# Thirty-four row gathers ahead of the scatters, thirteen between them

### What does this kernel compute?

```python
logits = jnp.einsum('btc,ec->bte', x, router_w)
top_vals, top_idx = jax.lax.top_k(logits, TOP_K)
gates = jax.nn.sigmoid(top_vals)
...
w_full = jnp.zeros((N, E), dtype=x.dtype).at[jnp.arange(N)[:, None], sel].add(gw)
gu = jnp.einsum('nc,ech->neh', xf, gate_up_w)
gate, up = jnp.split(gu, 2, axis=-1)
h = jax.nn.silu(gate) * up
out_all = jnp.einsum('neh,ehc->nec', h, down_w)
moe = jnp.einsum('ne,nec->nc', w_full, out_all).reshape(Bb, Tt, C)
sg = jnp.einsum('btc,sc->bts', x, shared_gate_w)
su = jnp.einsum('btc,sc->bts', x, shared_up_w)
shared = jnp.einsum('bts,cs->btc', jax.nn.silu(sg) * su, shared_down_w)
return moe + shared
```

### What was edited?

Before, all 47 gathers were issued ahead of the first scatter, with a wait before every second one from the ninth on. Now 34 are issued ahead, with a wait before each one that follows a shared addition and before every second one that follows a gate function; the other 13 are issued one behind every second scatter, from the first on.

```diff
+        AHEAD = 34
...
-                for s in range(TILES):
-                    if s >= ROWS_SEM and s % 2 == 0:
-                        c, i = divmod((s - ROWS_SEM) // 2, QT + HT)
-                        if i < QT:
-                            pool.wait_ge(y_read, c * QT + i + 1)
-                        else:
-                            pool.wait_ge(sg_done, min((c + 1) * HT + i - QT + 2, LATE * HT))
+                for s in range(AHEAD):
+                    c, i = divmod(max(s - ROWS_SEM, 0), QT + 2 * (HT - 1))
+                    if s >= ROWS_SEM and i < QT:
+                        pool.wait_ge(y_read, c * QT + i + 1)
+                    elif i >= QT and i % 2 == 0 and c < LATE - 1:
+                        pool.wait_ge(sg_done, (c + 1) * HT + 2 + (i - QT) // 2)
                     rows(s)
                 pool.wait_ge(rows_out, 16 * B)
                 for s in range(TILES):
...
                                             compute_op=ALU.add).then_inc(sum_out[s % NY], 16)
+                    if s % 2 == 0 and AHEAD + s // 2 < TILES:
+                        rows(AHEAD + s // 2)
```

### What did one profiled run look like?

The page is one execution under the profiler, slowest core; times in us unless marked ns, Lnnn a source line. Parts: engine busy times, 40 slices in busy tenths (PEclk is TensorE's granted clock), DMA queues, the critical chain, the costliest instruction groups (busy, mean ns, idle before and its releaser), DMA issues. The chain is left out here.

```text
span 1367.3 us, 19214 instructions
## 1 busy us (share of the span) xinstructions
PE 1251.6 (92%) x6164; PEld 612.7 (45%) x6164; DVE 871.5 (64%) x1998; ACT 710.2 (52%) x1290; POOL 522.4 (38%) x731
## 2 busy tenths in 40 slices
PE   6899989989999999999999999998899888999997
PEld 4232332323243324354454454454243334579996
DVE  4889789788878886458657557558768623322221
ACT  2246455556545655546546546546666552126664
POOL 4454251153303411227227227124513123575545
PEclk8799999999999999999999999999999999999998
DMA  8573422313440332132132132132523000894331
GB/s 245 147 248 86 139 70 79 112 60 120 137 131 25 108 94 70 39 108 75 43 100 80 42 97 85 46 88 86 133 88 83 11 16 17 308 293 52 38 37 13
DMA packets 113220, 131.58 MB, mean 96 GB/s; under 512 B 17018, under 2 KB 93306, under 8 KB 112868
## 3 DMA queue, kind: packets, MB, share of 16 engines
q1 hardware_dynamic: 102867, 119.91, 29.2%
q0 software_dynamic: 10256, 10.45, 4.4%
HBM read 83.25 MB, written 48.40 MB: 96 GB/s over the span
## 5 line engine op out<-in xcount | busy, mean ns | idle before, releaser
L1287 DVE TENSOR_REDUCE Mx<-bank 128x1 f32<-128x512 f32 x512 | 338.4, 684 | 204.6 <-PE bank L1021 202.5
L903 ACT ACTIVATE prob<-bank 128x512 f32<-128x512 f32 x576 | 332.3, 594 | 255.2 <-PE bank L1047 253.6
L1047 PE MATMUL bank<-QS,KS 99*128 99x512 bf16 x768 | 296.9, 388 | 36.2 <-ACT prob L903 18.9
L1021 PE MATMUL bank<-KS,QS 96*128 96x512 bf16 x768 | 298.4, 390 | 14.1 <-DVE Mx L1284 7.2
L1060 PE MATMUL bank<-prob,V 128*17 128x512 f32 x1536 | 206.1, 609 | 0.7 <-ACT prob L903 0.7
L903 ACT ACTIVATE prob<-prob 128x512 f32<-128x512 f32 x192 | 120.9, 630 | 158.3 <-DVE prob L1298 157.4
L1047 PEld LDWEIGHTS bank<-QS,KS 99*128 99x128 bf16 x768 | 74.9, 98 | 230.6 <-ACT prob L903 130.6
L1021 PEld LDWEIGHTS bank<-KS,QS 96*128 96x128 bf16 x768 | 76.2, 99 | 124.1 <-issue 48.3
L1284 DVE CUSTOM_DVE_ANT_0 bank<-bank,ff_h 128x512 f32<-128x512 f32 x128 | 87.8, 695 | 20.6 <-PE bank L1021 20.0
L740 POOL TENSOR_SCALAR parts<-rest 128x512 bf16<-128x512 f32 x47 | 29.3, 622 | 185.5 <-DVE rest L1247 184.9
L1594 POOL DMA_INDIRECT out<-yt,home x47 | 73.1, 1556 | 58.2 <-SPq L1551 40.4
(11 more groups left out here) (183 smaller groups left out, 1853.7 us busy)
## 6 DMA issues: line engine op xcount, KB each, us to landing
stack_scr<-parts SPq DMA_DIRECT2D x48, 384.0 KB, 2.6
QS<-stack_scr SPq DMA_DIRECT2D x47, 384.0 KB, 3.8
KS<-stack_scr SPq DMA_DIRECT2D x47, 384.0 KB, 4.8
stack_scr<-parts SPq DMA_DIRECT2D x48, 256.0 KB, 2.9
w_gu<-in_gate_up SPq DMA_DIRECT2D x16, 512.0 KB, 11.4
stack_scr<-parts SPq DMA_DIRECT2D x48, 128.0 KB, 2.9
cT<-in_ctxT SPq DMA_DIRECT2D x8, 512.0 KB, 5.4
w_dn<-in_down SPq DMA_DIRECT2D x16, 256.0 KB, 12.3
```

The source lines that it names most:

```text
L903: act.activation(prob[:, u % NP_, j, :], src, ACT.Exp, scale=CAST).then_inc(exp_done, 1)
L1021: pe.matmul(m, QS[0:STACK, h, qt * P:(qt + 1) * P], KS[0:STACK, h, :], start=True, stop=True).then_inc(s_full, 1)
L1047: pe.matmul(bankT[e % NT][:, :], KS[0:ROWS, h, kt * P:(kt + 1) * P], QS[0:ROWS, h, :], start=not on_pe, stop=True).then_inc(t_full, 1)
L1287: dve.tensor_reduce(dst, b, AX.X, ALU.max).then_inc(s_read, 1)
```

### How long did it take before?

| | us |
|---|---|
| median of 3 runs | 1368.26 |
| lowest, highest run | 1367.91, 1373.87 |
| profiled execution, own time | 1369.2 |
| its span | 1367.3 |
| TensorE matmul busy | 1251.6 (92%) |
| GpSimd busy | 522.4 (38%) |
| mean granted clock of TensorE | 0.973 of full |

### What happened to the run time?

The kernel needs nearly the same time, 0.25% more.

The changed kernel takes 1373.85 us (median of 21 runs, 1369.11 to 1378.58), the kernel before 1369.8 us (median of 21 runs beside them, 1366.12 to 1374.1). The ratio is 1.0025, with a 95% interval from 1.0014 to 1.0036: slower by about 3.4 us (0.0025 x 1369.8; the medians themselves are 4.05 us apart). The profiled execution has a span of 1372.0 us, beside 1367.3 before.

A forecast was written before the change was run, and what follows sets the result against it. TensorE was taken to bound the stage where the change acts, with GpSimd's added gathers nearly free; 1368.3 + 0.5 = 1368.8 us, range 1366.0 to 1372.8.

The forecast's parts named there:

- the sum: Whole kernel: 1368.3 us plus 0.5 us for the change, giving 1368.8 us.
- the mechanism of the lag: Between scatters: a 1.25 us gather hides where the next scatter must wait for a landing (4.19 us against 1.86), elsewhere delays.
- the lag: Chain of scatters: about 2.8 us net delay at scatter 25, kept by later scatters; scatter 36 9.0 us behind its tile.
- the early end of the gathers: Ahead of the scatters: the 34th gather ends near 1226.5, about 3 us earlier; the first scatter hardly moves.
- costs time only if it starves TensorE: Expert stage: TensorE bounds the kernel, its tile pace of 2.87 us stays, so GpSimd's work matters only by starving it.
- the last scatters, issued quickly, catch up again before the end: End of the kernel: the last scatters make up their delay; the whole change adds 0.5 us.
- the buffers: Four result buffers allow 7.3 us of lag against 9.0, 1.7 us over; ScalarE's slack should absorb most.
- The strongest way to the other side: Scatters' queue: each interleaved gather delays a landing about 1 us, TensorE stalls, about 1377 us; slower by over 0.5%: 0.09.

The follow-up runs named there:

- the one with seven: Changed kernel with the old waits ahead, 40 gathers ahead and only 7 between scatters, behind scatters 0 to 12; ratio to the kernel before 1.0021 (1.0004 to 1.0037).

### Why was the prediction wrong?

The prediction was 1368.8 us with no change beyond noise, against 1368.26 us of before. Measured were 1373.85 us against 1369.8, a ratio of 1.0025 (1.0014 to 1.0036). Of the 5.05 us between forecast and measurement 1.54 lie in the base, whose median came from three runs, and 3.5 in the change: the medians are 4.05 us apart where the sum had 0.5. That the change stays within 0.5%, which had a chance of 0.88, came true, but not for the reason given: the forecast had the scatters catch up, and they did not.

**The main cause.** The 13 gathers that now stand between scatters hold GpSimd up, and the chain of scatters, which ends the kernel, makes up only part of that before the end. With the 13 gathers left out and all else kept, the ratio is 0.9986 (0.9972 to 1.0001). With plain fills of on-chip memory in their place, which make no transfer and lengthen an interval between two scatters by 1.44 us where a gather does by 1.33, it is 1.0033 (1.0015 to 1.0050). In the profiles (scatters counted from 0 to 46) the changed kernel's chain is 5.08 us late at scatter 36, counted from the start of the expert stage, and 3.18 us late at the last scatter.

**Right: the mechanism of the lag.** A gather whose next scatter must wait for a landing hides, and another costs its full time: 1.33 us by the trace (3.19 less 1.86), foretold 1.25. That the new waits ahead of the scatters, the early end of the gathers and the first scatter would hardly matter also held: with the waits of before put back ahead of the first scatter and the 13 gathers kept between, the ratio is 1.0026. The first scatter came 1.36 us earlier and that was used up within nine scatters.

**Wrong, the step that decided: that GpSimd's work "costs time only if it starves TensorE", and that "the last scatters, issued quickly, catch up again before the end".** I took the end of TensorE's work for the end of the kernel. Both chains end within 1.5 us of each other: before the change the last result was in its buffer at 1357.9 us (ScalarE wrote it from 1357.44, in 0.47 us), and the last scatter began at 1359.33. The ten scatters behind scatter 36 take 18.6 us, and the ten results that they add took 25.9 us to be written (1331.59 to 1357.44), so the chain can make up 7.3 us there; the kernel before used 5.4 of it, all but 1.9. That can be read off the kernel before: three idle times of 1.11, 0.60 and 1.10 us at scatters 43 to 45, 1.9 us more than the usual 0.30 each. I never looked for them. 5.08 less 1.9 is 3.18, the delay of the last scatter; that is one account of the same profiles and no second proof. Had my own lag of 2.8 us been right, the sum should still have had 0.9 us for it. The 1.9 us hold for one execution: with the 13 gathers left out, in an execution with longer waits for landings, no idle time was left behind scatter 36.

**Wrong in size: the lag.** I foretold 2.8 us at scatter 25; it was 4.96. Of the 2.2 us between, 1.2 us are landing waits, which I had taken at one length: the eight scatters up to 25 that waited took 33.30 us from start to start before and 34.49 after, and 0.86 us of that is one interval, at scatter 17 (4.13 and 4.99). The rest is 1.33 in place of 1.25 for a gather, and the scatters up to the ninth, which came out 0.97 us late; of my 2.8 us, two gathers of 1.25 (ahead of scatters 13 and 21) leave only 0.3 for them. The landing waits are not the gathers' doing as far as these runs show: without the 13 gathers these same eight took 35.09 us, and with fills that lengthened an interval by 0.76 us 35.20.

**Right as an event, wrong as a cost: the buffers.** I foretold that four buffers would be too few by 1.7 us. ScalarE did wait for landings, 14.1 us in all, and TensorE's last gate and up product slid by 2.2 us (134.8 us behind the first, 132.6 before). But in the changed kernel with six buffers TensorE's 2.2 us came back and the loss stayed, 1.0031. While the scatters are the later chain, a stall of TensorE runs beside them and adds nothing.

**The strongest way to the other side** named a slower queue, with landings 1 us later and 1377 us. The kernel was slower, but not for that reason: the eight waits for landings up to scatter 25 were 1.19 us longer in all, not 1 us each, and fills in place of the gathers, with no transfer, lose as much.

The profile's 1.55 us for a scatter is not the time to its landing: in the changed kernel the trace gives 2.7 to 4.3 us from issue to landing, median 3.6. So one scatter has two prices here, 1.86 us when nothing depends on its landing and mostly 4.2 us or more when something does, and a gather between is free in the second case alone. The Trainium skill, in "Perfetto Trace Analysis", section "DMA Instruction — SWDGE (GPSIMD)", says that the profiled end of such an instruction is the end of descriptor generation and not of the data's movement; the trace agrees, with 1.55 us beside 3.6.

### What carries over to other kernels?

Where two engines' chains end within a few microseconds of each other, the slack of the second is as much part of the forecast as the path of the first: add the idle times of its last instructions before work is put on it. Filling "idle" time of an issuing engine is free only where its next instruction waits for something outside; put the filler there by the kind of wait, not by an even count. (A kernel with its gathers placed that way was not run.) And lost time on the busiest engine is no proof of cost: give it back in an experiment (here two more buffers) and see whether the end moves.

### What did the runs show of the hardware?

The wait for a scatter's landing is not one number. From start to start it was mostly 4.1 to 4.3 us in the profiled execution of the kernel before, 4.2 to 4.5 in that of the changed one, and mostly 4.3 to 4.6 us in those of the six kernels of the experiments, with or without transfers between. Single ones took far longer: 5.04 us at scatter 36 in the kernel before, 5.16 and 5.74 us at scatter 25 in two kernels with gathers between, 5.71 us at scatter 35 in the one with seven, where no gather was near. Scatter 19 took only 3.5 us in seven of the eight kernels and 3.76 in the other. What sets all this was not isolated.

GpSimd's indirect gathers held their pace under load: 0.94 to 0.96 us each after a first of 0.99, and 0.30 between, while the DMA engines moved 365 GB/s (1170 to 1215 us, before the change). Between scatters each took 1.01 to 1.02 us.
